# Decoder layer on one core: output projection and context attention merged into one stage

## The diff under test

`phase_projection` and `phase_cross` become one stage, `phase_context`. Its projection work is cut into items: per chunk two transposes of the attention output, two products (two blocks each) and two transposes of the normed rows. The items of chunk 0 run first, on six banks. The first two items of chunk 1 follow the scores of block 0. All later ones go through bank 7 alone, two in each of three of every four block iterations: one at the iteration's start, ahead of the transposes, one after the second part of the scores. On VectorE the LayerNorm statistics stand between the maximum and `weigh`, and `ln.apply` behind `context_term`. The block loop is written out instead of a hardware loop. The transposed context is loaded late in the causal attention and split there, in six pieces, the high part by ScalarE, the low part by GpSimd; the tensors that it overlays are the keys and queries of the upper chunks. The context itself is loaded in the new stage and split once, after the scores' first weights.

```diff
 # phase_attention
+                if ci == RELOAD + 1:
+                    sp.wait_ge(s_ready, 2 * (plan.last_step[last_of_third] + 1))
+                    sp.dma_start(keep["qT"][:, :, :], io["ctxT"].rearrange("(k p) l -> p k l", p=P)).then_inc(qT_in, 16)
...
+                if 0 <= n - 2 * BPC < PIECES:
+                    own = piece(n - 2 * BPC)
+                    pool.wait_ge(qT_high, n - 2 * BPC + 1)
+                    pool.tensor_tensor(qTl[:, own], qT[:, own], qTh[:, own], ALU.subtract).then_inc(qT_low, 1)
...
+                    n = item[1] - plan.first_step[RELOAD + 2]
+                    if item[2] == 1 and 0 <= n < PIECES:
+                        act.wait_ge(qT_in, 16)
+                        act.activation(qTh[:, piece(n)], qT[:, piece(n)], ACT.Copy).then_inc(qT_high, 1)
...
 # phase_context, in place of phase_projection and phase_cross
+        S, R, O, SPARE = 0, 4, 6, 7
+        HEAD = (4, 5, 0, 1, 6, 7)
+        ITEMS = [("attn", 0), ("attn", 1), ("proj", 0), ("proj", 1), ("norm", 0), ("norm", 1)]
...
+        def coming(i):
+            c, j = i // BPC + 1, 2 * (i % BPC)
+            return (c, j) if c < NC and j < len(ITEMS) else None
...
+            def between(i, last):
+                maximum(i)
+                item = coming(i)
+                if item and ITEMS[item[1]][0] == "proj":
+                    statistics(item[0])
+                if not last:
+                    weigh(i + 1)
+                context_term(i)
+                if item and ITEMS[item[1]][0] == "proj":
+                    ln.apply(dve, x1, cn, item[0])
+            for n in range(2):
+                read_item(1, n)
+            between(0, False)
+            for i in range(1, NB):
+                item = coming(i)
+                if item:
+                    read_item(*item)
+                low(i - 1, (0, 1, 2))
+                if item:
+                    read_item(item[0], item[1] + 1)
+                low(i - 1, (3,))
+                between(i, i == NB - 1)
                 normalise(i - 1)
...
+            for i in range(1, NB):
+                item = coming(i)
+                if item:
+                    read_item(*item)
+                high(i - 1, (0, 1, 2))
+                if item:
+                    read_item(item[0], item[1] + 1)
+                high(i - 1, (3,))
                 exponent(i)
+                if item and ITEMS[item[1]][0] == "proj":
+                    ln.root(act, item[0])
...
+            def make_item(c, j):
+                kind, k = ITEMS[j]
+                bank = bank_of(c, j)
+                if c:
+                    pe.wait_ge(item_read, number(c, j))
+                if kind == "attn":
+                    for b in range(BPC):
+                        last = pe.transpose(bank[:, b * P:(b + 1) * P], keep["attn"][:, c * BPC + b, k * P:(k + 1) * P], ident[:, :])
+                elif kind == "norm":
+                    pe.wait_ge(ln.done, (c + 1) * BPC)
+                    for b in range(BPC):
+                        last = pe.transpose(bank[:, b * P:(b + 1) * P], cn[:, c * BPC + b, k * P:(k + 1) * P], ident[:, :])
+                else:
+                    pe.wait_ge(wo_low, 1)
+                    pe.wait_ge(item_read, number(c, KD))
+                    for b in range(2):
+                        tok = slice((2 * k + b) * P, (2 * k + b + 1) * P)
+                        last = split_product(pe, bank[:, b * D:(b + 1) * D], [(ah[:, n, tok], al[:, n, tok], woh[:, n, :], wol[:, n, :])
+                                                                             for n in range(KD)])
+                last.then_inc(item_ready, 1)
...
+            for j in range(len(ITEMS)):
+                make_item(0, j)
             for chunk in range(4):
-                score(0, chunk, first=True)
-            with pe.Fori(1, NB) as i:
+                score(0, chunk)
+            make_item(1, 0)
+            make_item(1, 1)
+            for i in range(1, NB):
+                item = coming(i)
+                if item:
+                    make_item(*item)
                 turn(i - 1, 0)
                 turn(i - 1, 1)
                 score(i, 0)
                 turn(i - 1, 2)
                 score(i, 1)
+                if item:
+                    make_item(item[0], item[1] + 1)
                 turn(i - 1, 3)
                 score(i, 2)
                 score(i, 3)
                 attend(i - 1)
```

More of the change, by code:

```diff
@@ L48 @@
 LPAD = L + L % 2
+PLACE = -(-4 * KD * LPAD // 32) * 32
 FH, FD = 8, 32
@@ L55 @@
 NEGBIG = -1e30
-FREE = 1
 def tokens(c):
@@ L617, in phase_attention @@
         RELOAD = last_of_top + 5
+        last_of_third = max(ci for ci, (g, qc) in enumerate(chunks) if qc == NC - 2)
+        PIECES = 6
+        qT, qTh, qTl = (keep[n][:, :, :].rearrange("p k l -> p (k l)") for n in ("qT", "qTh", "qTl"))
+        piece = lambda n: slice(n * KD * LPAD // PIECES, (n + 1) * KD * LPAD // PIECES)
         diagonal_tiles = [u for u, (ci, qb, c, width, h) in enumerate(tiles) if c == qb // BPC]
@@ L801, in _, with phase_context @@
                     split_maxima(what, item[2])
-def phase_projection(nc, io, keep):
+def phase_context(nc, io, keep):
     x1, cn, cT, ch, cl = (keep[n] for n in ("x1", "cn", "cT", "ch", "cl"))
[L810 to L927, removed]
@@ L930, in phase_cross @@
-def phase_cross(nc, io, keep):
-    cT = keep["cT"]
-    with Phase(nc, "cross") as ph:
+    with Phase(nc, "context") as ph:
         qTh, qTl, qh, ql = (keep[n] for n in ("qTh", "qTl", "qh", "ql"))
@@ L946, in phase_cross @@
         pTh, pTl = ph.sb("pTh", [P, LB, P], F32R), ph.sb("pTl", [P, LB, P], F32R)
+        wo = prob[:, 0:KD * D].rearrange("p (k d) -> p k d", k=KD)
+        woh, wol = wh[:, 2 * KD:3 * KD, :], wl[:, 2 * KD:3 * KD, :]
+        ah, al = (a[:, 0:2 * KD, :].rearrange("p b d -> p (b d)").rearrange("p (k t) -> p k t", k=KD) for a in (wh, wl))
+        ln = LayerNorm(ph, "ln")
         banks = ph.ps("banks", [P, 8, CH])
-        S, R, O = 0, 4, 6
+        S, R, O, SPARE = 0, 4, 6, 7
+        HEAD = (4, 5, 0, 1, 6, 7)
         GROUPS = [list(range(t, min(t + 4, LB))) for t in range(0, LB, 4)]
@@ new lines, in phase_context @@
+        in_, w_in, b_in, wo_in, wcol_in, q_in, wo_high, wo_low, q_high, q_low, item_ready, item_read, attn_high, norm_high, o_added, dots, \
+            xb_done, split_s, split_done, cw_s, cw_ready, s_ready, nm_ready, exp_done, turned, high_done, low_done, o_ready, r_ready, \
+            o_done = map(ph.sem, (
+                "in", "w_in", "b_in", "wo_in", "wcol_in", "q_in", "wo_high", "wo_low", "q_high", "q_low", "item_ready", "item_read",
+                "attn_high", "norm_high", "o_added", "dots", "xb_done", "split_s", "split_done", "cw_s", "cw_ready", "s_ready", "nm_ready",
+                "exp_done", "turned", "high_done", "low_done", "o_ready", "r_ready", "o_done"))
@@ L958, in _, with number, bank_of @@
+        block = ph.stack.enter_context(nc.Block())
+        def number(c, j):
+            return len(ITEMS) * c + j
+        def bank_of(c, j):
+            return banks[:, HEAD[j] if c == 0 else SPARE, :]
+        def coming(i):
+            c, j = i // BPC + 1, 2 * (i % BPC)
+            return (c, j) if c < NC and j < len(ITEMS) else None
         @block.sync
         def _(sp):
+            sp.dma_start(wo, io["woutT"].rearrange("(k p) f -> p k f", p=P)).then_inc(wo_in, 16)
+            sp.dma_start(wcol[:, 0, :], io["w_cq"]).then_inc(wcol_in, 16)
+            sp.dma_start(wcol[:, 1, :], io["w_q"]).then_inc(wcol_in, 16)
+            sp.dma_start(w[:, :, :], io["ctx"].rearrange("(b p) d -> p b d", p=P)).then_inc(q_in, 16)
@@ L965, in _ @@
             sp.dma_start(keep["ones"][:, :], io["ones"]).then_inc(w_in, 16)
+            sp.wait_ge(q_low, 1)
+            sp.dma_start(w[:, 0:4 * KD, :], io["wlT"].rearrange("(k p) f -> p k f", p=P)).then_inc(w_in, 16)
         @block.gpsimd
@@ L969, in _ @@
             pool.wait_ge(b_in, 16)
-            for b in range(NB):
-                pool.tensor_tensor(keep["x1"][:, b, :], keep["x1"][:, b, :], keep["bias_f"][:, :], ALU.add).then_inc(xb_done, 1)
+            for c in range(NC):
+                pool.wait_ge(ln.done, (c + 1) * BPC)
+                for b in range(c * BPC, (c + 1) * BPC):
+                    pool.tensor_tensor(x1[:, b, :], x1[:, b, :], keep["bias_f"][:, :], ALU.add).then_inc(xb_done, 1)
             pool.wait_ge(w_in, 80)
+            pool.wait_ge(item_ready, number(NC - 1, 4))
             pool.tensor_copy(wh[:, KD:3 * KD, :], w[:, KD:3 * KD, :]).then_inc(split_s, 1)
@@ L980, in _, with read_item, statistics, weigh @@
         def _(dve):
-            def weigh(i, first=False):
+            def read_item(c, j):
+                kind, k = ITEMS[j]
+                bank = bank_of(c, j)
+                if kind == "attn":
+                    dve.wait_ge(attn_high, c * KD + k + 1)
+                    dve.tensor_tensor(al[:, k, :], bank, ah[:, k, :], ALU.subtract).then_inc(item_read, 1)
```

(143 more changed lines are left out.)

20 lines of the change are left out of this document (8 added, 12 removed).

## The program it belongs to

```python
x = x + attn(layernorm(x), w_qkv, w_out, b_out)          # 16 heads, causal
c, q = layernorm(x), ctx                                 # context attention:
cq = jnp.einsum('bcd,bqd,d->bcq', c, q, w_cq) + b_cq
s = (c @ w_c + b_c)[:, :, None] + (q @ w_q + b_q)[:, None, :] + cq
a = jax.nn.softmax(s, axis=2)
c2q_att = jnp.einsum('bcq,bqd->bcd', a, q)
b_att = jax.nn.softmax(jnp.max(s, axis=2), axis=1)
q2c_att = jnp.einsum('bc,bcd->bd', b_att, c)[:, None, :]
z = jnp.concatenate([c, c2q_att, c * c2q_att, c * q2c_att], axis=-1) @ W_l.T + b_l
x = x + z
x = x + ffn(layernorm(x))                                # 8 heads of 32, 16 experts, top 2
```

## Where the time went without the edit

| | us |
|---|---|
| median of 3 runs | 1194.95 (1191.22 to 1199.86) |
| the profiled execution, its own time | 1194.06 |
| its span in the profile | 1192.0 |
| TensorE busy in the span | 1071.1 |
| VectorE busy | 775.2 |
| ScalarE busy | 681.4 |
| projection stage, first transpose to last, from the timeline | 524.7 to 566.6 |
| cross stage, first score matmul to the last matmul, about | 571.7 to 752 |

### Its profile

The page is one execution under the profiler, slowest core; times in us unless marked ns, Lnnn a source line. Parts: engine busy times, 40 slices in busy tenths (PEclk is TensorE's granted clock), DMA queues, the critical chain, the costliest instruction groups (busy, mean ns, idle before and its releaser), DMA issues. The chain is left out here.

```text
span 1192.0 us, 18302 instructions
## 1 busy us (share of the span) xinstructions
PE 1071.1 (90%) x6617; PEld 620.1 (52%) x6617; DVE 775.2 (65%) x1756; ACT 681.4 (57%) x826; POOL 245.5 (21%) x295
## 2 busy tenths in 40 slices
PE   5889999999999999975799999796499999999997
PEld 4554443443444344345699999695243444444443
DVE  5668899888888888529565665374536455465343
ACT  4641367667776776645233333222378878878884
POOL 0001010110100013420400000122634424343443
PEclk9986699999999999978799999897699999999999
DMA  3000000000000100011100000003445556556442
GB/s 108 1 14 1 1 2 1 2 1 2 1 2 14 60 2 2 3 65 58 47 0 0 0 0 0 11 1 81 102 107 137 122 121 142 133 114 161 107 107 71
DMA packets 24572, 56.72 MB, mean 48 GB/s; under 512 B 4943, under 2 KB 15823, under 8 KB 20303
## 3 DMA queue, kind: packets, MB, share of 16 engines
q1 hardware_dynamic: 24496, 55.74, 19.3%
HBM read 46.02 MB, written 3.15 MB: 41 GB/s over the span
## 5 line engine op out<-in xcount | busy, mean ns | idle before, releaser
L726 ACT ACTIVATE att_prob<-att_banks 128x1024 f32<-128x1024 f32 (+3 forms) x320 | 270.6, 897 | 164.5 <-PE att_banks L684 163.4
L1564 ACT ACTIVATE ffn_hid<-ffn_banks 128x1024 f32<-128x1024 f32 x256 | 244.2, 1027 | 74.4 <-PE ffn_banks L1517 74.4
L748 DVE TENSOR_REDUCE att_pmax<-att_banks 128x1 f32<-128x512 f32 x384 | 242.4, 683 | 26.9 <-PE att_banks L662 25.8
L662 PE MATMUL att_banks<-keep_kst,keep_qst 62*128 62x512 f32 (+3 forms) x640 | 218.4, 480 | 11.5 <-DVE att_pmax L752 3.8
L662 PEld LDWEIGHTS att_banks<-keep_kst,keep_qst 62*128 62x128 f32 x640 | 101.8, 197 | 178.8 <-DVE att_pmax L748 106.5
L1517 PE MATMUL ffn_banks<-ffn_stack,keep_w 98*128 98x512 f32 x512 | 159.0, 431 | 21.5 <-issue 10.9
L1662 DVE SCALAR_TENSOR_TENSOR keep_v<-ffn_banks,keep_b,keep_attn 128x512 f32<-128x512 f32 x128 | 95.9, 750 | 125.5 <-PE ffn_banks L1525 111.0
L1482 POOL TENSOR_TENSOR keep_v<-keep_v 128x512 f32<-128x512 f32 x96 | 129.0, 1344 | 195.2 <-DVE keep_v L1662 191.4
L698 PE MATMUL att_banks<-att_prob,keep_vh 128*32 128x512 f32 (+3 forms) x1280 | 153.1, 553 | 0.1
L684 PE MATMUL att_banks<-keep_qst,keep_kst 64*128 64x512 f32 (+3 forms) x640 | 147.9, 404 | 5.4 <-ACT att_prob L726 5.1
L1517 PEld LDWEIGHTS ffn_banks<-ffn_stack,keep_w 98*128 98x128 f32 x512 | 89.4, 195 | 115.0 <-ACT ffn_hid L1564 83.3
(11 more groups left out here) (226 smaller groups left out, 1510.0 us busy)
## 6 DMA issues: line engine op xcount, KB each, us to landing
keep_attn<-scratch_gates SPq DMA_DIRECT2D x128, 256.0 KB, 4.6
ffn_stack<-ffn_th SPq DMA_DIRECT2D x32, 128.0 KB, 4.8
keep_attn<-in_x SPq DMA_DIRECT2D x4, 512.0 KB, 7.5
keep_x<-in_x SPq DMA_DIRECT2D x1, 2048.0 KB, 8.5
ffn_stack<-ffn_tl SPq DMA_DIRECT2D x16, 128.0 KB, 5.3
out<-keep_x SPq DMA_DIRECT2D x4, 512.0 KB, 6.2
keep_wf<-in_ctx SPq DMA_DIRECT2D x1, 1664.0 KB, 8.3
keep_wf<-in_ctxT SPq DMA_DIRECT2D x1, 1602.0 KB, 6.6
```

What stands on the lines that cost most here:

```text
L662: return pe.matmul(banks[:, bank, 0:width], qst[qc][rows, at(query(g, h, qb * P), P)], kst[c][rows, at(key(g, h, 0), width)], start=True, ...
L726: act.activation(prob[:, k % plan.SLOTS, heads, off:CH], banks[:, 2 * pair:2 * pair + 2, off:CH], ACT.Exp, scale=SCALE).then_inc(exp_done, 1)
L748: return dve.tensor_reduce(out, banks[:, bank, 0:width], AX.X, ALU.max)
L1564: act.activation(hid[:, first:first + len(own), :], banks[:, A + UB * (j % AS):A + UB * (j % AS) + len(own), :], ACT.Gelu).then_inc(gelu_d ...
```

## A guess before measuring

It took a chain of small steps over three engines to bound the head and a always busy TensorE the loop; 23.7 us saved less 12.3, 9 and about 1 left 1.4 us; it predicted 1192 us, 1181 to 1202.

## Timing with the edit

The edit hardly moved the run time (+0.45%).

The changed kernel takes 1199.96 us (median of 7 runs, 1197.69 to 1200.66) against 1194.35 us for the kernel before in the same rounds: a ratio of 1.0045, 95% interval 1.0026 to 1.0064. It is slower by about half a per cent. Timed again in other rounds its ratio was 1.0038 (1.0019 to 1.0057). The profiled execution took 1197.77 us with a span of 1195.7 us, 3.7 us more than the span before; the medians differ by 5.6 us. The rest of this document accounts for the 3.7 us of the traces.

What follows compares the result with a forecast made beforehand.

Steps and rivals of the forecast that it cites:

- The head: New stage up to the first block's transposes: they start about 34 us after the first projection transpose, not 57.6; 23.7 us saved.
- The moved matmuls: In the block loop: chunks 2 and 3 add 4.9 us each, chunk 1 some 2.5 us, 12.3 us in all.
- The wait for the LayerNorm: In the loop: normed rows' transpose waits for rows ready 7.7 us after the scores; about 3 us, three times, 9 us.
- the forecast's sum: Whole kernel: 23.7 us saved, less 12.3, 9 and about 1, leaves 1.4 us, nearly nothing.
- the slow case: TensorE's clock falls in each wait, as when the first block's transposes ran at half speed after 3.64 us idling: 1199 us.
- the context copies on ScalarE in the causal attention: ScalarE's copies of the context in the causal attention: may cost 0 to 3 us, about 1 in the sum.
- The fast case: In the loop: the new wait hides and TensorE never idles, 1182 us; chance of faster by over 1% 0.22.
- the attention's term: Cost of ScalarE's context copies in the causal attention, 0 to 3 us, entered in the sum as about 1.

## Review

### Why the prediction was wrong

It forecast 1192 us, 1181 to 1202, slightly faster. The time lies in the range, and the direction was wrong: the kernel is slower, by 0.45%.

**The main cause of the outcome:** the change moves the projection of chunks 1 to 3 out of a stage in which TensorE waits into a loop in which it never did, so the head (the new stage up to block 0's transposes) is 21.9 us shorter and the loop 22.2 us longer. The two cancel, and 3.2 us more in the causal attention, into which the change puts the split of the transposed context, are nearly the whole net loss in the traces (81.66 and 81.64 us for its end in two executions, against 78.48). About 12 us of the loop's 22.2 are the moved matmuls and transposes at their full price; leaving out 16 of the matmuls shortened their iteration by 1.9 us, 0.12 us each. The rest goes to the LayerNorm in the loop, first as TensorE's wait for it and then as VectorE's backlog: with the normed rows' transposes and the LayerNorm's apply each one iteration later, and every matmul kept, the loop took 179.8 in place of 188.4 us, 8.5 us less, and the kernel 0.9973 of the kernel before in place of 1.0038. That kernel pays 1.7 us for one collision of VectorE with GpSimd which the changed kernel doesn't have, so the LayerNorm's share is about 10 us, an estimate from these two. This is the one experiment with every matmul kept that made the merge a gain by its time. Both kernels without GpSimd's subtractions in the attention stayed slower than the kernel before, 1.0028 and 1.0035.

**The head, forecast 23.7 us shorter, was 21.9.** The first scores came 20.0 us into the stage, forecast 19.6. The scores took 6.9 us, as forecast. From their end to block 0's transposes it took 8.8 us, forecast 7.4, and most of the difference is a step that the forecast did not have: ScalarE loads a table for 1.28 us between block 0's maximum and its exponent. In the kernel before the same load ends 9 us before the exponent starts. All seven traces of the merged stage have it there; no kernel was run without it, so its price is read from the trace and not measured by an experiment. The two transposes that take turns in one bank were in the forecast. The products behind them ran at half clock, 0.21 us from one matmul to the next, but cost nothing: TensorE waited 1.80 us behind them for the exponent, and 3.50 us with 8 matmuls fewer.

**The moved matmuls, forecast 12.3 us, held.** Chunk 2 brings 4.9 us of work by the forecast; with the LayerNorm out of the way its four iterations took 5.4 us more than empty ones.

**The wait for the LayerNorm, forecast 3 us three times, held in size:** 2.65, 2.65 and 2.64 us. VectorE had the rows ready 7.2 us after the scores, forecast 7.7. What the forecast's sum lacked is what comes with the wait. Behind two of the three the clock fell, and those iterations took 16.26 and 16.24 us in place of 15.09, 2.3 us in all; this stood in the prediction only as the slow case. Its figure of 1199 us is close to the measured 1199.96 by luck, as these falls make only 2.3 of the 7 us between it and the 1192 us forecast. The row that this case was read from is not plain half speed either: eight transposes took 1.58 us there, where they take 1.04 at full and 1.91 at half clock. And the wait hid a second delay: with the three waits and the two falls gone, about 10 us together, the loop won 5.7 us, since VectorE's low splits then came late by the same LayerNorm work, 6.1 us of waits in all.

**The step that failed: "the context copies on ScalarE in the causal attention may cost 0 to 3 us", taken as about 1.** The split there cost 3.2 us, the largest miss of the sum, and not on ScalarE. The forecast priced ScalarE's share and had no term for GpSimd's subtractions. With GpSimd's six subtractions taken out of the attention and ScalarE's copies left in, its end took 77.6 us, below the kernel before. The cost ran over three engines: a cast of VectorE that takes 0.17 us took 1.29 us while a subtraction of GpSimd ran, TensorE waited 2.32 us for it in place of 1.06, and then ran at half clock. The cast and the wait are long in all five traces with the subtractions (81.6 to 82.2 us for the attention's end) and short in all three without (77.6, 78.5 and 79.9 us). The Trainium skill has the mechanism, on its page SBUF — State Buffer under Who interferes with whom: GpSimd reads and writes SBUF through a port pair that VectorE shares, and an instruction of VectorE that needs the pair stands until the other has ended. By that rule, the trace agrees: the cast ended 0.04 us after GpSimd's instruction. How much of the 3.2 us is the fallen clock can't be told apart from the wait; with both splits out the clock fell right behind a wait of 1.07 us, which the kernel before has too and without that fall, and 1.4 us of the 3.2 stayed. The time didn't come back with the split moved to the start of the new stage: with GpSimd's subtractions moved there as one, it stretched a subtraction of VectorE from 0.69 to 3.99 us and the head was 3.4 us longer (1.0028); with ScalarE's copies moved as well the head was 0.5 us longer (1.0035).

**The sum left 1.4 us and the figure given was 1192, 3 us below 1194.95.** No row stood behind the difference. The fast case of 1182 us has none either: without the wait and the attention's term the sum gives 11.4 us less, 1183.6. With 21.9 in place of 23.7, 22.2 in place of 21.3 and 3.2 in place of 1, the same sum gives 3.5 us slower, and the two spans are 3.7 us apart. The medians differ by 5.6 and 5.3 us; the 2 us above are not explained. The profiled execution of the changed kernel was itself 2.2 us below its median.

### What to carry to other kernels

Work moved from a stage in which the limiting engine waits into one in which it never does costs its full time there, so what a merge can win is only the waiting that goes away; subtract the moved matmuls first. In a software-pipelined loop give a result that comes over several engines a full iteration before the limiting engine needs it, and put its steps on the helper engine where that engine itself waits, not ahead of the steps that the next block needs: here that was worth 8.5 us, and without it the merge was a loss. After a merge look at what ScalarE has to load before each function that the limiting engine waits for: here a load of 1.28 us came to stand between the first maximum and its exponent. An idle GpSimd is no free place for large float32 copies and subtractions as long as VectorE has short steps on the critical path.

### What the runs showed of the hardware

- A GpSimd subtraction of 534, 1024 or 3204 elements a partition (1.30, 2.37 and 6.95 us) stretched VectorE instructions that ran beside it: a cast of 16 elements from 0.17 to 1.29 us, a subtraction of 256 elements from 0.43 to 2.54 us, one of 512 elements from 0.69 to 3.99 us. VectorE's reads of PSUM at the same time, the maxima of 512 elements at 0.69 us, did not grow. A cast of GpSimd did the same as its subtractions: beside one of 1024 elements (1.04 us) a cast of VectorE of 256 elements took 1.01 us in place of 0.29.
- The granted clock fell behind waits of TensorE of 2.3 to 3.6 us often but not always: behind two of three equal waits of 2.65 us in the loop of the changed kernel, by the intervals the same two in all four traces that have them, and once behind a wait of 1.07 us. Shortening TensorE's work before a wait can cost time that way: 8 matmuls fewer made a wait 1.7 us longer, the clock fell behind it, and the iteration was 1.3 us longer.
- Written out, an iteration of the loop took 10.94 us, as a hardware loop 10.97.
- ScalarE loads a table in 1.28 us when it changes between the square root and the exponent: between 500 and 760 us there are two loads in the kernel before and eight in the changed one. The six in the loop ended before the maximum that the exponent waits for, and the exponent started 0.03 or 0.04 us after it; only the one ahead of the first exponent was waited for, with the exponent 1.37 us after the maximum.
